# Window attention: the mask inside the scores' contraction, four transfers each for q and k, and GpSimd's rotation ahead of its squares

### What is the reference?

```python
q = l2norm(q) * qs;  k = l2norm(k) * ksc
q = q * cos * scale + rotate_half(q) * sin * scale
k = k * cos * inv   + rotate_half(k) * sin * inv
mask = (it < jb) | (it > jb + w) | (jb == -1)
sim = jnp.einsum('bhwie,bhwje->bhwij', bq, bk2) * QK_SCALE
sim = jnp.where(mask, -jnp.finfo(sim.dtype).max, sim)
attn = jax.nn.softmax(sim, -1)
out = jnp.einsum('bhwij,bhwje->bhwie', attn, bv2)
```

### Which lines change?

The mask matmul goes. Each head gets its own q and k tile of 128 rows: 64 rows of the head and 64 rows that hold, for q, a selector of the query's place in two windows, and, for k, 0 or -1e30 for each key; these rows are loaded once. A q or k is placed by four transfers of 64 rows each (before: eight of 32 rows for q, four of 64 rows for k), and all four come after the row's own shift in unit 1 (before: half ahead of it). GpSimd runs `rotate` before `square_sum`. A memset of q's tile on GpSimd and the mask's copies on VectorE go; the tile of a feed-forward square shares memory with another.

```diff
-            def place(i, pair):
-                if i == Q:
-                    sp.wait_ge(z["qbd_zero"], 1)
+            def place(i):
                 pi = i // 2
                 need(sp, p["scale_dve"], i + 1)
-                for a in range(2):
-                    if i % 2 == K:
-                        sp.dma_start(kb[64 * a:64 * a + 64, pi % 2, pair, WIN:], kst[64 * pair:64 * pair + 64, a, :]) \
-                            .then_inc(k_in, 16)
-                        continue
+                for pair in range(2):
                     for h in range(2):
-                        to, of = 64 * a + HALF * h, 64 * pair + HALF * h
-                        sp.dma_start(qbd[to:to + HALF, pi % 2, pair, h, :], qst[of:of + HALF, a, :]).then_inc(q_in, 16)
+                        to, of = slice(64 * h, 64 * h + 64), slice(64 * pair + HALF * h, 64 * pair + HALF * h + HALF)
+                        if i % 2 == K:
+                            sp.dma_start(kh[to, pi % 2, pair, h, WIN:], kst[of, :, :]).then_inc(k_in, 16)
+                        else:
+                            sp.dma_start(qh[to, pi % 2, pair, h, :], qst[of, :, :]).then_inc(q_in, 16)
...
+            sp.wait_ge(z["first_zero"], 1)
+            for h in range(2):
+                rows = slice(64 - 64 * h, 128 - 64 * h)
+                sp.dma_start(qh[rows, :, :, h, :], seen_q).then_inc(z["seen_in"], 16)
+                sp.dma_start(kh[rows, :, :, h, :], seen_k).then_inc(z["seen_in"], 16)
             for un in range(FIRST, LAST):
...
-                if 0 <= i - 1 < 2 * NG:
-                    place(i - 1, 0)
                 if u == 1 and 0 <= n - 1 < ROWS:
                     shift_row(n - 1)
                 if 0 <= i - 1 < 2 * NG:
-                    place(i - 1, 1)
+                    place(i - 1)
...
                     for hd in range(GH):
-                        pe.matmul(bank[5][WIN * hd:WIN * hd + WIN, at_:at_ + 64],
-                                  qbd[:, pi % 2, hd // 2, hd % 2, t0:t0 + WIN],
-                                  kb[:, pi % 2, hd // 2, t0:t0 + 2 * WIN],
-                                  start=(wl == 0), stop=False)
-                pe.matmul(bank[5][:, :], identb[:, :], maskb[:, 0:512] if first else maskb[:, 512:1024],
-                          start=False, stop=True).then_inc(p["s_mm"], 1)
+                        mm = pe.matmul(bank[5][WIN * hd:WIN * hd + WIN, at_:at_ + 64],
+                                       qh[:, pi % 2, hd // 2, hd % 2, t0:t0 + WIN],
+                                       kh[:, pi % 2, hd // 2, hd % 2, t0:t0 + 2 * WIN], start=True, stop=True)
+                mm.then_inc(p["s_mm"], 1)
...
             tokens_lo(0)
-            pool.wait_ge(z["cm_done"], B)
-            pool.memset(qbd, 0.0).then_inc(z["qbd_zero"], 1)
             for un in range(FIRST, LAST):
...
                 if 0 <= i < 2 * NG:
+                    rotate(i)
                     square_sum(i)
-                    rotate(i)
```

More of the change, by code:

```diff
@@ L99, in program @@
             gwq, gwk, gwv, gwg1, gwg2, gwg, gwo, router_t, ew1, ew2,
-            rot, blocks, ident, mask, out):
+            rot, blocks, ident, seen_q, seen_k, out):
     ctx = ExitStack()
@@ L117, in program @@
         mean_s = sbuf("mean_s", 128)
-        identb = sbuf("identb", 128, BF16)
-        maskb = sbuf("maskb", 2 * 512, BF16)
         consts = sbuf("consts", 4)
@@ L125, in program @@
         xraw = sbuf("xraw", T)
-        ARENA = 38300
+        ARENA = 39340
         arena = sbuf("arena", ARENA)
@@ L154, in program @@
         t4, sqs, lnb, fln, frs, xh = xc, lsq, lln[:, 0, :], lln[:, 1, :], lrs[:, 0, :], lrs[:, 1, :]
-        qbd = take(2 * 2 * 2 * T).rearrange("p (s p2 h t) -> p s p2 h t", s=2, p2=2, h=2)
-        kb = take(2 * 2 * (WIN + T)).rearrange("p (s p2 t) -> p s p2 t", s=2, p2=2)
+        qh = take(2 * 2 * 2 * T).rearrange("p (s p2 h t) -> p s p2 h t", s=2, p2=2, h=2)
+        kh = take(2 * 2 * 2 * (WIN + T)).rearrange("p (s p2 h t) -> p s p2 h t", s=2, p2=2, h=2)
         vflat = take(2 * 2 * 4 * GD)
@@ L175, in program @@
         rc = take(2 * UW).rearrange("p (s w) -> p s w", s=2)
-        xf, fxc, fsq = take(T), take(T), take(T)
+        xf, fxc = take(T), take(T)
         gg = take(3 * T).rearrange("p (j t) -> p j t", j=3)
+        fsq = gg[:, 0, :]
         hh = take(3 * T).rearrange("p (j t) -> p j t", j=3)
@@ L194, in program @@
         rwx = rwflat.rearrange("p (b t) -> p b t", b=B)
-        maskf = rwflat[:, 0:2 * 512]
         m_run = take(B * (T + 1)).rearrange("p (b t) -> p b t", b=B)
@@ L269, in program @@
                   "hb_pool h2_pool acc_pool ckh_act "
-                  "ck_in cm_gate relu_act relu_dve kk_act cm_done first_zero qbd_zero "
+                  "ck_in cm_gate relu_act relu_dve kk_act cm_done first_zero seen_in "
                   "fin_sum sel_made kp_mm kp_hi kp_lo qp_mm qp_hi qp_lo eg_hi eg_lo g1_mm g1_copy z_mm z_copy abs_act gexp_act gln_act gk_dve egk_act "
@@ L281, in _ @@
                 sp.dma_start(dst[:, :], src).then_inc(z["const_in"], 16)
-            sp.dma_start(maskf, mask).then_inc(z["const_in"], 16)
             xtiles = x.rearrange("b (m p) c -> p (b m) c", p=128)
@@ L417, in variance @@
                 pe.matmul(bank[7][:, :], mean_s[:, :], lsq[:, j % 2, :], start=True, stop=True).then_inc(s["var_mm"], 1)
-            pe.wait_ge(z["const_in"], 16 * 4)
+            pe.wait_ge(z["const_in"], 16 * 3)
             for m in range(TILES):
@@ L518, in scores @@
                 need(pe, p["sub_dve"], un)
+                if un == 0:
+                    pe.wait_ge(z["seen_in"], 16 * 4)
                 if hf == 0:
+                    need(pe, q_in, 64 * (pi + 1))
                     need(pe, k_in, 64 * (pi + 1))
-                    need(pe, q_in, 128 * (pi + 1))
-                first = un % UNITS % 2 == 0
                 for wl in range(UW):
@@ L918, in centred_square @@
                 need(act, p["fxc_dve"], m + 1)
+                need(act, p["hh_dve"], 3 * m)
                 act.activation(fsq, fxc, ACT.Square).then_inc(p["fsq_act"], 1)
@@ L1112, in _ @@
             dve.wait_ge(z["x_copied"], B)
-            dve.wait_ge(z["const_in"], 64)
-            dve.tensor_copy(identb[:, :], ident_s[:, :])
-            dve.tensor_copy(maskb[:, :], maskf)
+            dve.wait_ge(z["const_in"], 16 * 3)
             link(dve.tensor_scalar(wfull, wfull, col(P_W), None, ALU.add))
@@ L1202, in _ @@
             dve.wait_ge(z["cm_done"], B)
-            dve.memset(kb[:, :, :, 0:WIN], 0.0)
+            dve.memset(kh[:, :, :, :, 0:WIN], 0.0)
             dve.memset(vb[0:WIN, :, 1, 0, :], 0.0)
@@ L1447, in rotate @@
                 if kind == Q:
-                    need(pool, q_in, 128 * pi)
+                    need(pool, q_in, 64 * pi)
                 else:
@@ L1515, in _ @@
             pool.wait_ge(z["padded"], 1)
-            pool.wait_ge(z["const_in"], 64)
+            pool.wait_ge(z["const_in"], 16 * 3)
             for b in range(B):
@@ L1607, in rotary, with seen @@
     return np.ascontiguousarray(np.tile(tabs.transpose(2, 0, 1), (GH, 1, 1)))
-def masks():
+def seen():
     import numpy as np
[L1613 to L1620, removed]
+    q, t = np.arange(64)[:, None], np.arange(T)[None, :]
+    which = (t % (2 * WIN) == q).astype(np.float32)
+    t = np.arange(-WIN, T)[None, :]
+    block, k = t // WIN, t % WIN
+    hidden = np.where(block % 2 == q // WIN, k > q % WIN, k < q % WIN) | ((block < 0) & (q < WIN))
+    keys = np.where(hidden, -1e30, 0.0).astype(np.float32)
+    return np.repeat(which[:, None, :], 4, axis=1), np.repeat(keys[:, None, :], 4, axis=1)
 def kernel(**inputs):
@@ L1656 @@
         "rot": rotary(), "blocks": np.kron(np.eye(4), np.ones((32, 32))).astype(np.float32),
-        "ident": np.eye(128, dtype=np.float32), "mask": masks(),
+        "ident": np.eye(128, dtype=np.float32), "seen_q": seen()[0], "seen_k": seen()[1],
     }
```

### What did one profiled run look like?

One profiled execution on the slowest core, in us unless ns is written; L12 is line 12 of the kernel. 1 busy time (PEld: TensorE's weight loads), 2 busy tenths in 40 slices (PEclk: granted clock), 3 DMA queues, 4 the chain that ended last, 5 costly groups with the idle time before them and its releaser, 6 DMA issues.

```text
span 1996.7 us, 59326 instructions
## 1 busy us (share of the span) xinstructions
PE 1852.0 (93%) x24176; PEld 1235.3 (62%) x24176; DVE 1537.5 (77%) x2329; ACT 1345.4 (67%) x2323; POOL 1247.5 (62%) x1109
## 2 busy tenths in 40 slices
PE   6167899999999999999999999999999999889997
PEld 2024666666666766666666666666666667426774
DVE  3755787888888878788877878877888888358997
ACT  4344777778677777778776777777677777464443
POOL 0864675786666866668765687666786666104764
PEclk9679999999999999999999999999999999898999
DMA  4001444444554444544445444454444444110000
GB/s 130 0 0 40 113 125 122 107 109 121 129 129 100 105 119 120 134 113 109 116 117 130 100 107 118 104 134 114 111 107 126 111 105 103 44 50 1 1 1 22
DMA packets 115256, 187.12 MB, mean 94 GB/s; under 512 B 26158, under 2 KB 44204, under 8 KB 114860
## 3 DMA queue, kind: packets, MB, share of 16 engines
q1 hardware_dynamic: 114988, 183.32, 36.3%
HBM read 21.76 MB, written 1.05 MB: 11 GB/s over the span
## 4 chain that ended last, share of the span: by engine, by line
PE 71%; DVE 8%; POOL 6%; issue 5%; SPq 5%; DMA 3%; ACT 3%; DVEq 0%; POOLq 0%; ACTq 0%
PE bank L556 8%; PE bank L527 8%; PE bank L567 6%; PE bank L500 6%; SPq L320 4%; PE bank L475 4%; PE bank L477 4%; PE bank L476 3%; PE bank L539 3%; PE bank L591 3%; PE bank L608 3%; PE bank L600 3%; DVE arena L1216 3%; PE bank L531 2%; PE bank L735 2%
## 5 line engine op out<-in xcount | busy, mean ns | idle before, releaser
L1216 DVE SCALAR_TENSOR_TENSOR arena<-bank,arena 128x512 f32<-128x512 f32 x768 | 531.2, 734 | 125.6 <-POOL arena L1453 88.8
L1457 POOL TENSOR_TENSOR arena<-arena 128x512 f32<-128x512 f32 x192 | 200.5, 1044 | 446.7 <-DVE arena L1251 446.7
L908 ACT ACTIVATE arena<-bank 64x512 f32<-64x512 f32 x384 | 227.5, 592 | 120.2 <-PE bank L539 117.5
L556 PEld LDWEIGHTS bank<-arena 128*64 128x64 f32 x6144 | 194.8, 138 | 129.8 <-issue 125.0
L1452 POOL TENSOR_TENSOR arena<-arena 128x512 f32<-128x512 f32 x192 | 256.6, 1336 | 21.0 <-DMA arena<-arena 20.7
L1442 POOL TENSOR_TENSOR arena<-arena 128x512 f32<-128x512 f32 x192 | 246.3, 1283 | 25.7 <-ACT arena L884 25.5
L914 ACT ACTIVATE arena<-bank 128x512 f32<-128x512 f32 x192 | 114.4, 596 | 209.0 <-PE bank L556 208.6
L1241 DVE TENSOR_REDUCE arena<-bank 128x8 f32<-128x512 f32 x192 | 131.9, 687 | 150.4 <-PE bank L531 150.2
L1453 POOL TENSOR_TENSOR arena<-arena 128x512 f32<-128x512 f32 x192 | 246.6, 1284 | 0.0
L1235 DVE SCALAR_TENSOR_TENSOR arena<-bank,arena 128x1024 f32<-128x1024 f32 x192 | 233.0, 1213 | 0.9 <-ACT bank L891 0.9
L527 PE MATMUL bank<-arena 128*32 128x64 f32 x12288 | 213.7, 222 | 14.0 <-issue 12.4
(11 more groups left out here) (244 smaller groups left out, 3759.2 us busy)
## 6 DMA issues: line engine op xcount, KB each, us to landing
arena<-arena SPq DMA_DIRECT2D x768, 64.0 KB, 2.0
arena<-arena SPq DMA_DIRECT2D x384, 128.0 KB, 2.9
arena<-arena SPq DMA_DIRECT2D x96, 384.0 KB, 3.5
arena<-in_wqkv SPq DMA_DIRECT2D x36, 256.0 KB, 4.3
arena<-arena SPq DMA_DIRECT2D x96, 96.0 KB, 3.5
arena<-in_wo SPq DMA_DIRECT2D x6, 512.0 KB, 4.7
xraw<-xres SPq DMA_DIRECT2D x24, 128.0 KB
arena<-xres SPq DMA_DIRECT2D x24, 128.0 KB, 2.3
```

Of the source, the lines that this page charges most:

```text
L556: mm = pe.matmul(o[:, j // 2, :, j % 2, :], vb[:, pi % 2, 1 - j % 2, 2 * hf + j // 2, DH * hd:DH * hd + DH], pts[:, j, :, WIN * hd:WIN * h ...
L908: ins = act.activation(pts[rows, :, k, :], bank[6][rows, :].rearrange("p (j c) -> p j c", j=4), ACT.Copy)
L1216: return dve.scalar_tensor_tensor(t4[:, o, :], bank[a][:, :], lp[:, i // 2 // GROUPS // B, gain:gain + 1], rot_s[:, at_ + t, :], ALU.mult, ...
```

### How long did it take before?

| | |
|---|---|
| median of three runs | 1998.07 us |
| profiled execution's own time, its span | 1998.51 us, 1996.7 us |
| TensorE matmuls busy | 1852.0 us (93%) |
| VectorE busy | 1537.5 us (77%) |
| ScalarE busy | 1345.4 us (67%) |
| GpSimd busy | 1247.5 us (62%) |
| TensorE's share of the chain that ended last | 71% |
| mean granted TensorE clock | 0.971 |

### Did it help?

Change in run time: +0.82%.

The changed kernel takes 2013.24 us, the median of seven runs (2006.57 to 2018.94), where the kernel before took 1997.99 us on the same chip: 1.0082 times as long, with a 95% interval of 1.0064 to 1.0101. That is 15 us slower. The profiled execution took 2013.24 us with a span of 2011.4 us, at a mean granted clock of 0.973 (0.971 before).

What follows compares the result with a forecast made beforehand. The prediction took TensorE to bound the kernel where the change acts. From 1998 us it took 44 for the mask matmuls and added 16 for norm matmul waits, giving 1970 us, 8 times in 10 between 1950 and 1990.

Steps and rivals of the forecast that it cites:

- TensorE bounds the kernel, so only work or waits on it move the end: Middle of the main phase: TensorE is busy 397.3 of 400 us, so only work taken from it or new waits count.
- 192 mask matmuls at 0.23 us give 44 us: TensorE, one mask matmul in each of 192 units: removing them saves 0.23 us each, 44 us in all.
- The fewer q transfers lie off the path and count nothing: Transfers of q: fewer of them, like the lost GpSimd memset, lie off TensorE's path; counted as nothing.
- The order costs 0.7 us in each of the two units with least TensorE work, 34 us at most, of which 16 remain because bubbles of before are replaced: GpSimd's rotation before the squares delays TensorE's norm matmul: 24 rows x 2 x 0.7 = 34 us at most, 16 counted.
- VectorE no longer waits for the rotation, which offsets part of it: VectorE's 88.8 us wait for the rotation goes; starting about 1.2 us earlier cuts the norm matmul's 1.9 us lateness to 0.7.
- The rival, a wait of the norm matmul in every unit and 2050 us: TensorE's norm matmul waits in all 192 units, 0.5 - 0.23 us each, 52 us more, ending at 2050 us; slower: 0.07.

### Why was the prediction wrong?

The main cause is GpSimd's new order. It puts two rotation halves of about 1.3 us each ahead of the sum of squares, and TensorE's norm matmul, which reads that sum, then stands and waits for it: 67.3 us over the run, 56.6 of them in two of the eight units of a row, none before. With this order alone undone the changed kernel took 1951.2 us instead of 2013.2: the order costs 62 us, and the rest of the change gains 47 us against the 1998 us of before. The sum is the 15 us measured.

- *TensorE bounds the kernel, so only work or waits on it move the end.* This held. With the order undone TensorE was busy 398.8 of 400 us and the time fell; with the order it was busy 384.8 of 400 and the time rose. The Trainium skill, "TensorE: Matmul & The Clock Gate", section "The mechanism", says that matmuls start and end in program order, "strict FIFO, no reordering". The trace agrees: during the 1.92 us for which one norm matmul waited, none of the values' matmuls behind it, which did not need the squares, began.

- *192 mask matmuls at 0.23 us give 44 us.* Mis-sized: with the mask matmul alone left out the kernel took 1981.1 us, 17 us less. A unit that is bound by TensorE got 0.16 to 0.18 us shorter, not 0.23, and only five of the eight units of a row got shorter; in the other three TensorE stood still more instead, and it was busy for 393.4 of 400 us. The kernel before had been read in its fullest stretch: 397.3 of 400 us there, 393.8 and 395.3 in the next two stretches of 400 us.

- *The fewer q transfers lie off the path and count nothing.* This failed, in the kernel's favour. Between the kernel without mask matmuls (1981.1 us) and the changed kernel with the order undone (1951.2 us) lie 30 us, in just those three units. What differs between the two in every unit is mainly the transfers. Four take 2.5 us to issue, eight took 5.0; GpSimd's rotation, which must wait for them before it reuses its buffer, waited 26.6 us for the eight and not at all for the four; and TensorE was busy for 398.8 of 400 us instead of 393.4. That number, shape or place in the queue alone gives the 30 us is not shown: the three changed together. With q in eight transfers of yet another shape the changed kernel with the order undone took 1992.6 us. The Trainium skill, "DMA: Bandwidth & Descriptors", section "Rules for kernel authors", says of two transfers to disjoint partition halves that they run one after the other and that one transfer for both is better. The 30 us go the way of this rule, with half as many transfers of twice the rows, but no run here changed the number alone.

- *The order costs 0.7 us in each of the two units with least TensorE work, 34 us at most, of which 16 remain because bubbles of before are replaced.* This is the step that gave the wrong sign: the order costs 62 us. Against the same kernel with the order undone, the first of the two units (unit 2, counted from 0) is 1.52 us longer and the second (unit 6) 1.09 us, and 24 x 2.61 = 63 us. Three things were wrong. In unit 2 the rotation, now first, also brought its wait for a transfer into the chain (0.82 us in one unit read from the trace; 15.9 us over the run in this unit, 24.4 in all), and the norm matmul behind it waited 1.36 us a row. Taking 15.9 / 24 = 0.66 us off leaves about the 0.7 us foreseen, but that is an estimate and no run isolates it. The second unit was not unit 3, which has the next least time from one norm matmul to the next (7.31 us before), but unit 6 (7.55 us), with 0.92 us a row, where the chain starts late on ScalarE after the GELU functions. And the bubbles that the waits were to replace go with the rest of the change anyway: with the order undone TensorE stood still for only 1.2 of 400 us.

- *VectorE no longer waits for the rotation, which offsets part of it.* The wait did go: the products' idle time that ended at GpSimd's rotation fell from 88.8 to 14.2 us. It bought little, since VectorE then waited for the projection instead (36.8 us before, 76.6 after): TensorE itself was late.

- *The rival, a wait of the norm matmul in every unit and 2050 us.* It named the right wait. It struck mainly two units of eight, with 0.9 to 1.4 us, instead of all with 0.5.

How much the order costs depends on what stands around it. Put into the kernel before by itself it cost 95 us (2093.3 us); the rotation there waits 78.4 us for its eight transfers. In the changed kernel it cost 62 us, with 24.4 us of such waits. Two attempts to soften it without undoing it fell short. With the norm matmul moved behind the values' matmuls the kernel took 1996.6 us: unit 2 gained 0.69 us and unit 6 nothing; VectorE's sums there waited 0.70 us longer for ScalarE's exponent. With the transfers ahead of the row's shift it took 2014.8 us: part of the wait moved to the mean over the shifted row. That the exponent was late because ScalarE had first waited for the moved norm matmul is read from the trace and not isolated.

### What carries over to other kernels?

When two results of one in-order engine go to two consumers, follow each to the engine that bounds the kernel, and put first the one that this engine waits for; a large wait in the profile (VectorE's 88.8 us here) may belong to the consumer that has slack. A task moved to the front brings its own waits with it: here the rotation's wait for a transfer had not held up the norm matmul as long as the squares' sum went first. And when slack of 1 to 2 us decides, work it out for every kind of unit, with all engines in the chain, since a saving or a delay counts only in the units where that engine sets the pace.

### What did the runs show of the hardware?

The mask matmul's own record says 0.39 us, the next matmul started 0.23 us after it, and without it a unit got 0.16 to 0.18 us shorter. The difference is in the transposes behind it. The same stretch of the timeline, before and after (start, duration):

```profile
906.22 0.39 PE L531 MATMUL bank<-maskb,identb 128*128 128x512 bf16 x1
...
906.44 0.60 PE L539 MATMUL bank<-ident_s,arena 128*128 128x128 f32 x4
...
906.80 0.48 PE L475 MATMUL bank<-xs_hi,wq_hi 128*128 128x512 f32 x1
```

```profile
910.27 0.66 PE L538 MATMUL bank<-ident_s,arena 128*128 128x128 f32 x4
...
910.68 0.48 PE L475 MATMUL bank<-xs_hi,wq_hi 128*128 128x512 f32 x1
```

From the first transpose to the projection it is 0.36 us behind the mask matmul and 0.41 us behind the scores, so 0.05 of the 0.23 us comes back there. Over all units the medians say the same: from the last score matmul to the first transpose 0.378 us before and 0.150 after, from there to the projection 0.356 and 0.411, together 0.17 us less. The cause was not tried. Also unexpected was how much the shape of a transfer weighs: q in eight transfers that read 16 rows of two pieces kept the DMA engines busy for 41.3% of the span, and eight that read 32 rows of one piece for 36.6% (the kernel with the mask left out), with about the same bytes (184.96 and 183.32 MB on the queue) and k in four transfers both times. As k's transfers differ in shape between these two, the closer comparison is the changed kernel with the order undone, with the same k and q in four transfers that read 32 rows of two pieces: 37.6%. Why was not tried.
